# GpSimd adds squared norms for half of the columns, 18 early tiles, the last inverses ahead of the last index search, the entry's products on GpSimd

## The chip, the cores and the metric

The kernel runs on one core of a Trainium2 chip. The metric is the device time of one execution in microseconds (us). The engines are TensorE (PE in the profile), VectorE (DVE), ScalarE (ACT), GpSimd (POOL) and SyncE (SP), which issues most DMAs.

## The reference, cut to what matters

Four graph layers are applied in turn to x (4096 x 128) with one dense adjacency adj (4096 x 4096), each as `x = x + layer(max(layernorm(x), 0), adj)`. The two places that the change touches are the hyperbolic transform ahead of the first product with adj, and the nearest-neighbour search of the last layer:

```python
# layer 0, ahead of adj @ xt
mx = h @ weight.T                      # norms of h and mx, and mx . bias, enter mobius_matvec / mobius_add
res = proj(mobius_matvec(weight, h)); h = proj(mobius_add(res, hyp_bias)); xt = logmap0(h)
...
# layer 3
z = leaky_relu(_lap_mul(A, x) @ W1 + b1)
d2 = sq[:, None] + sq[None, :] - 2.0 * (z @ z.T)
S = exp(-sqrt(max(d2, 0) + 1e-10) / 2)
S = where(ranks(S) < 4, S, 0.0)        # the four nearest of each row
out = _lap_mul(S + A, x) @ W2 + b2
```

## The kernel before, in words

Rows are in 32 tiles of 128. Each layer's product with adj is two "sweeps" (one for each half of 2048 output columns) over 32 tiles of adj, 1 MB each from HBM. Most tiles are split into a high and a low part (ScalarE writes `hi`, VectorE `lo`) and multiplied in three passes; the tiles of `WHOLE`, and all of the last layer's, go as float32 in one. Each engine's instructions stand in the order of the code; semaphores tie the engines together.

**Entry.** VectorE takes the statistics of each half of x, ScalarE writes `rows` (h), TensorE transposes h and multiplies it (mx). ScalarE sums the squares of mx (both halves) and of h (second half, `hh1`). VectorE multiplies and sums the squares of h (`hh0`, `hh_sum0`), and for each half mx times the bias (`mb`, `mb_sum`). From `floor` on, some fifty small VectorE steps work out scales `a_out` and `c_out`. ScalarE then writes c times the bias in quarters (`cb_q`), and VectorE writes the operand in quarters of four tiles; the first sweep's TensorE work waits for `out0`, all 16 tiles of the half.

**Ball epilogues.** After sweeps 0 and 1 the accumulated half is turned back to row order by `mix_quarter`, a multiplication by the identity.

**Search.** For each row tile k TensorE computes distances to all 4096 columns in four chunks c of two banks; each bank takes four matmuls, of which the last (`two_rows`, L1299) adds the squared norms of the columns. ScalarE's `leave(k)` moves each chunk to SBUF (L782) into one of three buffers `dist`, free once tile k-3 is ranked. VectorE's `rank(k)` takes the eight largest (L1141) and their indices (L1143). Per group g of four row tiles: `weigh` and `root` (ScalarE), `invert` (VectorE, L1148) and `settle` (GpSimd, L1214 to L1224), which scales the group's operand rows. GpSimd runs `settle(g)` as soon as group g is ready. `AFTER` says behind which k TensorE puts an "early" tile of the last layer's product; `whole(s, t)` waits for `settle` of the group of t. The early ones (`EARLY`) are accumulated during the search, the rest (`LATE`) behind it.

**Tail.** SyncE stores the settled rows to HBM. When all are stored, GpSimd issues 128 indirect DMAs (four for each k, L1243) that fetch neighbour rows; ScalarE scales them, VectorE adds them, TensorE adds the sums in (`near_quarter`) between the late tiles. The last copies of ScalarE (L793) are behind its last scaling in its program.

Of the kernel before, what the change touches and what calls it, by code (L numbers as in the profile page):

```python
# [26 lines left out]
EARLY = 14  # L27
DISTS = 3
NEAR = 8
# [30 lines left out]
for _s in range(LAST):  # L60
# [5 lines left out]
WEIGHT = {"ball": "ident", "swish": "swish", "swish_norm": "swish", "columns": "out",  # L66
# [10 lines left out]
        "v": [n + "0" for n in NORM_V] + [n + "1" for n in NORM_V]  # L77
        + ["hT_00", "hT_10", "hT_20", "hT_30", "hh0", "hh_sum0", "hT_01", "hT_11", "hT_21", "hT_31"]
        + ["mb0", "mb_sum0", "mb1", "mb_sum1", "floor", "h_clip"]
        + ["h_" + n for n in ARTANH_V]  # L80
        + ["hn_inv", "arg", "arg2", "cap", "mx_inv", "q", "q_sq", "x2", "xy", "xy1", "top", "left", "x2y2",
           "den", "den_floor", "den_inv", "top_q", "a", "c", "ax2", "cxy", "m_half", "m_part", "cc", "m_sum",
           "m_guard", "m_floor", "m_clip"]
        + ["m_" + n for n in ARTANH_V] + ["m_inv2", "m_scale", "a_out", "c_out", "out0", "out1"],
        "a": ["std0", "h_00", "h_10", "h_20", "h_30", "std1", "h_01", "h_11", "h_21", "h_31",
              "mx_sq0", "hh1", "mx_sq1", "norms", "h_ln", "tanh", "m_norm", "m_ln"]
        + [f"cb_{q}{h}" for h in range(2) for q in range(4)],
        "p": [f"{n}_{q}{h}" for h in range(2) for n in ("hT", "mx") for q in range(4)]},
# [79 lines left out]
AFTER = {8 + (23 * n) // EARLY: t for n, t in enumerate(EARLY_TILES)}  # L168
assert len(AFTER) == EARLY and all(k < NK and settled_in(t) <= (k - 8) // GROUP for k, t in AFTER.items())
# [9 lines left out]
NEAR_IN = {13: (0, 0), 19: (0, 1), 25: (0, 2), 30: (0, 3), 36: (1, 0), 41: (1, 1), 47: (1, 2)}  # L179
FOLD_IN = 34  # L180
# [24 lines left out]
def graph_layers(nc, x, adj, adj_t, w_ball_t, b_ball, w_swish, b_swish, w_in, w_out, w_embed, b_embed,  # L205
# [40 lines left out]
    with ExitStack() as ctx:  # L246
# [16 lines left out]
        weights = {n: sb("weight_" + n, [P, P]) for n in ("ident", "ball", "swish", "in", "out", "embed", "last")}  # L263
        bias = {n: sb("bias_" + n, [P, P]) for n in ("swish", "embed", "last")}
        ball_bias = sb("ball_bias", [P, P])
        bias["ball"] = ball_bias
        bb = sb("bb", [P, 8])
        stats = sb("stats", [P, NK, 6])
        SMALL = 37
        sm = sb("sm", [P, SMALL, NK])  # L270
        col_part = sb("col_part", [P, 2, NK])
        row_part = sb("row_part", [P, 2, NK])
        deg, pos, one, inv_sum = (sb(n, [P, NK]) for n in ("deg", "pos", "one", "inv_sum"))
# [3 lines left out]
        sq_part = sb("sq_part", [HK, 2, 2, P], F32R)  # L277
        near_w = sb("near_w", [P, NK, TOPK])
        pairs = sb("pairs", [P, 2, GROUP, 2])
# [46 lines left out]
        def sink(i):  # L326

            return hi[:, i, :]
# [14 lines left out]
        step = {"v": sem("v_step"), "a": sem("a_step"), "p": sem("p_step")}  # L343
        setup_v, setup_a, setup_g = sem("setup_v"), sem("setup_a"), sem("setup_g")
# [3 lines left out]
        neg_done = sem("neg_done")  # L348
        biased = sem("biased")
# [49 lines left out]
        def wait_operand(eng, s, g):  # L399

            half = g // (NG // 2)
            if s < 2:
                wait(eng, "v", 0, f"out{half}")
# [34 lines left out]
        def pair(n):  # L438

            return ps[:, 2 * pair_of(n):2 * pair_of(n) + 2, :]  # L440

# [134 lines left out]
        def _(act):  # L576
# [6 lines left out]
            def w(i):  # L583

                return sm[:, i, :]
# [119 lines left out]
            def enter():  # L705
# [12 lines left out]
                for h in range(2):  # L718
                    if h == 1:
                        for _ in square_sums(0, "hh1", by_tile(sink(2)), half_of(rows, 1), half_of(w(9), 1)):  # L720
                            pass
# [3 lines left out]
                wait(act, "v", 0, "hh_sum0")  # L725
# [49 lines left out]
            def leave(k):  # L775

                for c in range(4):
                    n = 4 * k + c
                    act.wait_ge(zz_done, n + 1)
                    if c == 0 and k >= DISTS:  # L780
# [3 lines left out]
                                         bias=neg_sq[:, k:k + 1], scale=2.0).then_inc(zz_out, 1)  # L784

# [76 lines left out]
        def _(dve):  # L862
# [5 lines left out]
            def w(i):  # L868
                return sm[:, i, :]
# [12 lines left out]
            def norm_stats(e, tiles, v, when, part=""):  # L882
# [13 lines left out]
                yield next(when, None)  # L896
                wait(dve, "a", e, "std" + part)
# [43 lines left out]
            def enter():  # L941
# [6 lines left out]
                pad = [flat(half_of(operand[0], h)) for h in range(2)]  # L948
                for h in range(2):
# [3 lines left out]
                    if h == 0:  # L953
                        did(0, "hh0", nc.vector.tensor_tensor(by_tile(pad[0]), half_of(rows, 0), half_of(rows, 0), ALU.mult))
                        did(0, "hh_sum0", row_sum(half_of(w(9), 0), by_tile(pad[0])))
                for h in range(2):
                    wait(dve, "a", 0, f"mx_sq{h}")
                    did(0, f"mb{h}", nc.vector.tensor_tensor(by_tile(pad[h]), nat(h), per_feature(ball_bias), ALU.mult))
                    did(0, f"mb_sum{h}", row_sum(half_of(w(13), h), by_tile(pad[h])))
# [12 lines left out]
                did(0, "q", nc.vector.tensor_tensor(w(28), w(27), w(28), ALU.mult))  # L972
                did(0, "q_sq", nc.vector.tensor_tensor(w(29), w(28), w(28), ALU.mult))
# [29 lines left out]
                for h in range(2):  # L1003
# [6 lines left out]
                    did(0, f"out{h}", ins)  # L1010
# [181 lines left out]
            for g in range(NG - 1, NSG):  # L1192
                invert(g)
# [9 lines left out]
        def _(pool):  # L1203
# [6 lines left out]
            def settle(g):  # L1210
# [22 lines left out]
            for g in range(NSG):  # L1233
                settle(g)
                if g < 2:
                    add_bias(g)
# [214 lines left out]
```

## Time and profile before

| | us |
|---|---|
| median of 3 runs (lowest to highest) | 1718.38 (1717.37 to 1721.18) |
| the profiled execution | 1718.54 |
| its span, first to last instruction | 1716.7 |
| busy: TensorE, VectorE, ScalarE, GpSimd | 1627.1, 1350.0, 1133.7, 157.6 |

The span is read in three pieces: the entry until the first product with adj at 66 us, the sweeps until about 1220 us, then the search until about 1536 us and the tail. A row of a timeline gives start, duration, engine, line, operation, result<-operands, shape, count, and in brackets the idle time ahead of it and who ended it.

### The profile page before, as it was taken

Reading aid. Unit: us, or ns where it says so; the run is one execution under the profiler, and the core shown is the slowest. Engines: PE = TensorE matmul, PEld = TensorE weight load, DVE = VectorE, ACT = ScalarE, POOL = GpSimd, SP = SyncE. Lnnn points to the kernel's source line nnn. Section 1 sums busy time; section 2 is a strip of 40 time slices with the busy share of each in tenths; the row PEclk is TensorE's granted clock in tenths of the full one; section 3 lists DMA queues with packets and bytes.
Section 4 is the critical chain, followed back from the end, with each engine's and each line's share of the span. In section 5 each row is a group of like instructions: output and inputs, shape, how many; then the busy total and the mean of one; then the engine's idle time right before and its main releaser. Section 6 shows DMA issues by size and latency. Waiting matters only on the chain.

```text
span 1716.7 us, 19445 instructions
## 1 busy us (share of the span) xinstructions
PE 1627.1 (95%) x6698; PEld 1204.5 (70%) x6698; DVE 1350.0 (79%) x1154; ACT 1133.7 (66%) x1341; POOL 157.6 (9%) x206
## 2 busy tenths in 40 slices
PE   3499899999999999999999999999998999999998
PEld 3277686777878787777788787877775767754454
DVE  6687888878888988888888889888699999971122
ACT  7777977777767878777776676767564555552232
POOL 0000000000000000000000000000001110027775
PEclk9699999999999999999999999999999999999999
DMA  5298896989889898999888897979201212239997
GB/s 189 99 379 332 318 382 230 337 322 346 339 318 367 299 386 297 370 326 368 329 323 338 315 374 260 381 279 348 75 0 49 80 54 76 80 105 341 346 320 241
DMA packets 76318, 460.02 MB, mean 268 GB/s; under 512 B 9361, under 2 KB 19025, under 8 KB 22097
## 3 DMA queue, kind: packets, MB, share of 16 engines
q1 hardware_dynamic: 72144, 450.62, 71.1%
q0 software_dynamic: 4096, 8.40, 1.4%
q8 instruction: 45, 0.74, 0.2%
q14 instruction: 33, 0.26, 0.0%
HBM read 454.75 MB, written 4.19 MB: 267 GB/s over the span
## 4 chain that ended last, share of the span: by engine, by line
PE 67%; DVE 12%; ACT 6%; POOL 5%; DMA 5%; issue 4%; ACTq 0%; POOLq 0%; DVEq 0%; SPq 0%
PE ps L1380 51%; POOL operand L1243 5%; DVE lo L924 4%; PE ps L1317 3%; PE ps L1295 3%; PE ps L1297 3%; PE ps L1257 3%; PE ps L1296 2%; PE ps L1299 2%; DMA operand<-rows,sm 2%; DVE sm L1143 2%; DVE sm L1141 2%; DMA raw<-adj_t 2%; DMA raw<-adj 1%; ACT hi L686 1%
## 5 line engine op out<-in xcount | busy, mean ns | idle before, releaser
L924 DVE TENSOR_TENSOR lo<-raw,hi 128x2048 fp32r<-128x2048 f32 x345 | 789.5, 2291 | 147.7 <-PE ps L1380 105.5
L1380 PE MATMUL ps<-hi,split_x 128*128 128x512 f32 x2896 | 722.0, 391 | 0.0
L1380 PEld LDWEIGHTS ps<-hi,split_x 128*128 128x128 f32 x2896 | 546.2, 189 | 119.1
L686 ACT CAST hi<-raw 128x2048 fp32r<-128x2048 f32 x230 | 438.0, 1913 | 155.6 <-DMA raw<-adj_t 138.2
L1380 PE MATMUL ps<-lo,split_x 128*128 128x512 f32 x1448 | 407.2, 403 | 19.8 <-DVE lo L924 16.9
L1380 PEld LDWEIGHTS ps<-lo,split_x 128*128 128x128 f32 x1448 | 259.1, 188 | 110.5 <-issue 49.0
L683 ACT ACTIVATE hi<-raw 128x2048 fp32r<-128x2048 f32 x123 | 235.6, 1917 | 73.9 <-DMA raw<-adj 41.0
L1317 PE MATMUL ps<-raw,operand 128*128 128x512 f32 x472 | 208.2, 597 | 6.5 <-issue 6.5
L1317 PEld LDWEIGHTS ps<-raw,operand 128*128 128x128 f32 x472 | 89.6, 192 | 111.5 <-issue 110.4
L1214 POOL TENSOR_TENSOR pairs<-near_w 128x8 f32<-128x8 f32 (+2 forms) x9 | 1.8, 200 | 1428.4 <-ACT near_w L768 1428.4
L1243 POOL DMA_INDIRECT operand<-rows,sm x128 | 121.9, 952 | 41.1 <-issue 36.3
L756 ACT ACTIVATE operand<-operand,near_w 128x128 f32<-128x128 f32 x128 | 40.9, 390 | 124.2 <-DMA operand<-rows,sm 124.2
L1127 DVE TENSOR_TENSOR operand<-operand 128x256 f32<-128x256 f32 x32 | 13.7, 428 | 138.8 <-ACT operand L756 138.8
L1295 PE MATMUL ps<-hi 128*128 128x512 f32 x256 | 108.3, 423 | 3.6 <-ACT work L782 1.4
L1297 PE MATMUL ps<-hi 128*128 128x512 f32 x256 | 102.0, 399 | 0.0
L1296 PE MATMUL ps<-hi 128*128 128x512 f32 x256 | 101.0, 394 | 0.0
L1299 PE MATMUL ps<-lo,two_rows 128*128 128x512 f32 x248 | 96.7, 390 | 0.0
L782 ACT ACTIVATE operand<-ps,neg_sq 128x1024 f32<-128x1024 f32 x44 | 48.8, 1116 | 56.1 <-PE ps L1299 52.0
L1380 PE MATMUL ps<-raw,operand 128*128 128x512 f32 x112 | 51.6, 609 | 32.0 <-DVE operand L1008 32.0
L782 ACT ACTIVATE work<-ps,neg_sq 128x1024 f32<-128x1024 f32 x44 | 48.7, 1115 | 42.5 <-PE ps L1299 42.4
L782 ACT ACTIVATE raw<-ps,neg_sq 128x1024 f32<-128x1024 f32 x40 | 44.4, 1115 | 35.0 <-PE ps L1299 34.2
L1168 DVE TENSOR_TENSOR split_x<-operand,split_x 128x512 fp32r<-128x512 f32 x95 | 65.1, 685 | 0.3
(213 smaller groups left out, 1306.1 us busy)
## 6 DMA issues: line engine op xcount, KB each, us to landing
raw<-adj_t SPq DMA_DIRECT2D x354, 1024.0 KB, 5.1
raw<-adj SPq DMA_DIRECT2D x64, 1024.0 KB, 5.3
kept<-adj_t SPq DMA_DIRECT2D x5, 1024.0 KB, 9.5
operand<-rows,sm POOLq DMA_INDIRECT x128, 4.4
out<-res SPq DMA_DIRECT2D x8, 256.0 KB, 4.5
rows<-operand SPq DMA_DIRECT2D x7, 256.0 KB, 5.6
rows<-operand SPq DMA_DIRECT2D x1, 192.0 KB, 2.0
ball_bias<-b_ball SPq DMA_DIRECT2D x1, 64.0 KB, 3.0
```

Source lines behind the costliest of these rows:

```text
L683: nc.scalar.activation(hi[:, n % HI, :], tile, ACT.Identity, accum_out=sums[:, half, bass.ds(t + BODY * i, 1)]).then_inc(hi_ready, 1)
L686: nc.scalar.copy(hi[:, n % HI, :], tile).then_inc(hi_ready, 1)
L782: nc.scalar.activation(dist[k % DISTS][:, c * 2 * BANK:(c + 1) * 2 * BANK], pair(n).rearrange("p b n -> p (b n)"), ACT.Identity, bias=neg_ ...
L924: nc.vector.tensor_tensor(lo[:, n % LO, :], loaded(s, t), hi[:, n_hi % HI, :].bitcast(F32), ALU.subtract).then_inc(lo_ready, 1)
L1168: nc.vector.tensor_tensor(split_x[:, n % 2, :, 1, :], operand[src][:, bass.ds(GROUP * g + BODY * i, GROUP), :], split_x[:, n % 2, :, 0, :] ...
L1243: nc.gpsimd.indirect_dma_start(near_rows[:, k % NEAR, t, :], None, rows_dram, bass.IndirectOffsetOnAxis(ap=top_at[:, k, t:t + 1], axis=0)) ...
L1295: nc.tensor.matmul(bank, z_lo, zT[:, 0, cols], start=True, stop=False)
L1296: nc.tensor.matmul(bank, z_hi, zT[:, 1, cols], start=False, stop=False)
L1297: nc.tensor.matmul(bank, z_hi, zT[:, 0, cols], start=False, stop=False)
L1299: ins = nc.tensor.matmul(bank, two_rows[:], sq_row[:, cols], start=False, stop=True)
L1317: ins = nc.tensor.matmul(ps[:, 4 * half + b, :], operand[src][:, t, :], loaded(s, t)[:, b * BANK:(b + 1) * BANK], start=(t == FIRST[half]) ...
L1380: ins = nc.tensor.matmul(ps[:, 4 * half + b, :], w, tile[:, b * BANK:(b + 1) * BANK], start=(t == 0 and j == 0), stop=True, skip_group_che ...
```

## The change

GpSimd computes h times h and h times (W^T b), and VectorE only sums them; TensorE first makes W^T b (`bw_parts`, `bw`), since mx . b = h . (W^T b). ScalarE's `hh1` and VectorE's `hh0`, `mb0`, `mb1` are gone. The operand's quarters release the first sweep's banks one by one. In the ball epilogues the identity product becomes a transpose. In the search, from tile 6 on, the two_rows matmuls of chunks 0 and 1 are left out, and GpSimd adds `sq_wide` (the doubled squared norms, spread over the partitions once after tile 4) to those 2048 columns in SBUF; `rank` waits for it. GpSimd's `settle` is cut in two: `total(g)` behind the adds of the k with k % 4 = 2, `settle(g-1)` behind those with k % 4 = 0. There are 18 early tiles instead of 14. `add_bias` moves ahead of the adds. The last two `invert` move ahead of the last L1143. The diff shows, in order: the constants, TensorE's rule for chunks 0 and 1, ScalarE's copy behind `leave(4)` and its wait ahead of `norms`, VectorE's `rank(k)`, GpSimd's two functions and its loop, and TensorE's ball epilogue and first product tile. Small tensors share space with `sq_wide` (not shown).

```diff
-EARLY = 14
+EARLY = 18
+SPREAD_AT, ADD_FROM, ADDED = 4, 6, 2
-NEAR_IN = {13: (0, 0), 19: (0, 1), 25: (0, 2), 30: (0, 3), 36: (1, 0), 41: (1, 1), 47: (1, 2)}
-FOLD_IN = 34
+NEAR_IN = {13: (0, 0), 19: (0, 1), 25: (0, 2), 30: (0, 3), 35: (1, 0), 40: (1, 1), 45: (1, 2)}
+FOLD_IN = 33
...
+        def added_later(k, c):
+            return k >= ADD_FROM and c < ADDED
...
+                if k == SPREAD_AT:
+                    act.wait_ge(sq_spread, 1)
+                    nc.scalar.activation(sq_wide[:], acc(0), ACT.Copy, scale=2.0).then_inc(sq_kept, 1)
...
-                wait(act, "v", 0, "hh_sum0")
+                wait(act, "v", 0, "hh_sum1")
                 did(0, "norms", nc.scalar.activation(sm[:, 11:13, :], sm[:, 9:11, :], ACT.Sqrt))
...
+                if k >= ADD_FROM:
+                    dve.wait_ge(sq_added, ADDED * (k - ADD_FROM + 1))
                 nc.vector.max(top[:, k, :], dist[k % DISTS]).then_inc(ranked, 1)
+                if k == NK - 1:
+                    for g in range(NG - 1, NSG):
+                        invert(g)
...
+            def enter_products():
+                pool.wait_ge(setup_g, 4)
+                pad = [half_of(operand[0], h) for h in range(2)]
+                for h in range(2):
+                    wait(pool, "a", 0, f"h_3{h}")
+                    if h == 1:
+                        wait(pool, "v", 0, "hh_sum0")
+                    nc.gpsimd.tensor_tensor(pad[0], half_of(rows, h), half_of(rows, h), ALU.mult).then_inc(squared, 1)
+                    wait(pool, "v", 0, "hb_sum0" if h == 1 else "bw")
+                    nc.gpsimd.tensor_tensor(pad[1], half_of(rows, h), per_feature(bias_row), ALU.mult).then_inc(squared, 1)
...
+            def add_squares(k):
+                if k == ADD_FROM:
+                    pool.wait_ge(sq_kept, 1)
+                for c in range(ADDED):
+                    cols = slice(2 * BANK * c, 2 * BANK * (c + 1))
+                    pool.wait_ge(zz_out, 4 * k + c + 1)
+                    nc.gpsimd.tensor_tensor(dist[k % DISTS][:, cols], dist[k % DISTS][:, cols], sq_wide[:, cols], ALU.add
+                                            ).then_inc(sq_added, 1)
+            for k in range(ADD_FROM, NK):
+                add_squares(k)
+                g = k // GROUP - 1
+                if k % GROUP == 2:
+                    total(g)
+                if k % GROUP == 0 and g >= 1:
+                    settle(g - 1)
+            settle(NG - 2)
+            for g in range(NG - 1, NSG):
+                total(g)
+                settle(g)
...
+                        ins = nc.tensor.transpose(nat(half)[:, k, :], by_tile(yT)[:, k, :], weights["ident"][:])
...
+                            if s == 0 and t == 0:
+                                wait(pe, "v", 0, f"out_{b}0")
```

The `AFTER` table follows from `EARLY`: early tiles stood behind k = 8, 9, 11, 12, 14, 16, 17, 19, 21, 22, 24, 26, 27, 29, and now stand behind k = 8, 9, 10, 11, 13, 14, 15, 16, 18, 19, 20, 22, 23, 24, 25, 27, 28, 29. The one behind k = 16 is tile 8 (group 2), behind k = 20 tile 12 (group 3), behind k = 24 tile 16 (group 4).

The entry on VectorE, from the scale of the second half (SCALAR_TENSOR_TENSOR 128x16) to the first step that follows the norms (128x64), before:

```order
L898 RECIPROCAL sm<-sm 128x16
L899 SCALAR_TENSOR_TENSOR sm<-sm 128x16
L952 COPY work<-ps 128x512 x4
L954 TENSOR_TENSOR operand<-operand 128x2048
L876 TENSOR_REDUCE sm<-operand 128x16
L952 COPY work<-ps 128x512 x4
L958 TENSOR_TENSOR operand<-ps,ball_bias 128x2048
L876 TENSOR_REDUCE sm<-operand 128x16
L958 TENSOR_TENSOR operand<-ps,ball_bias 128x2048
L876 TENSOR_REDUCE sm<-operand 128x16
L961 TENSOR_SCALAR sm<-sm 128x64
```

The same stretch of VectorE in the changed kernel:

```order
L926 COPY near_w<-ps 128x128
L928 RECIPROCAL sm<-sm 128x16
L929 SCALAR_TENSOR_TENSOR sm<-sm 128x16
L988 COPY work<-ps 128x512 x4
L899 TENSOR_REDUCE sm<-operand 128x16
L988 COPY work<-ps 128x512 x4
L899 TENSOR_REDUCE sm<-operand 128x16 x2
L994 TENSOR_SCALAR sm<-sm 128x64
```

The three products have left VectorE, and one of the four sums stands later, behind `q`.

GpSimd in the search before, for one group (of four row tiles): the three small steps of the total, the scale, and the four operand rows.

```order
L1214 TENSOR_TENSOR pairs<-near_w 128x8
L1216 TENSOR_TENSOR gs<-pairs 128x4
L1218 TENSOR_TENSOR gs<-gs,deg 128x4
L1220 TENSOR_TENSOR gs<-dlast,droot 128x4
L1224 TENSOR_SCALAR operand<-operand,gs 128x128 x4
```

GpSimd in the changed kernel from k = 14 to k = 17 (the 128x1024 rows are the adds of a tile's chunks 0 and 1):

```order
L1296 TENSOR_TENSOR raw<-raw,sq_wide 128x1024 x2
L1266 TENSOR_TENSOR pairs<-near_w 128x8
L1268 TENSOR_TENSOR gs<-pairs 128x4
L1270 TENSOR_TENSOR gs<-gs,deg 128x4
L1296 TENSOR_TENSOR operand<-operand,sq_wide 128x1024 x2
L1296 TENSOR_TENSOR work<-work,sq_wide 128x1024 x2
L1276 TENSOR_TENSOR gs<-dlast,droot 128x4
L1280 TENSOR_SCALAR operand<-operand,gs 128x128 x4
L1296 TENSOR_TENSOR raw<-raw,sq_wide 128x1024 x2
```

Between the total and the scaling of a group now stand the adds of two row tiles, the second of them k = 16 itself.

The end of the search on VectorE before:

```order
L1141 MAX sm<-work 128x8
L1143 MAX_INDEX sm<-sm,work 128x8
L1148 RECIPROCAL dlast<-gs 128x3
L1148 RECIPROCAL dlast<-gs 128x1
```

And in the changed kernel:

```order
L1178 MAX sm<-work 128x8
L1188 RECIPROCAL dlast<-gs 128x3
L1188 RECIPROCAL dlast<-gs 128x1
L1183 MAX_INDEX sm<-sm,work 128x8
```

The last two inverses have moved ahead of the index search of k = 31.

## Rows read from the trace of the kernel before

**Rows 1.** The page's first line.

```profile
span 1716.7 us, 19445 instructions
```

**Rows 2.** Timeline of the entry.

```profile
14.95 6.26 ACT L713 ACTIVATE operand<-res,sm 128x128 f32<-128x128 f32 x16 [0.60 <-DVE sm L899]
...
21.70 0.18 DVE L899 SCALAR_TENSOR_TENSOR sm<-sm 128x16 f32<-128x16 f32 x1
...
41.63 2.29 DVE L958 TENSOR_TENSOR operand<-ps,ball_bias 128x2048 f32<-128x2048 f32 x1 [4.47 <-ACT hi L615]
...
43.96 2.29 DVE L876 TENSOR_REDUCE sm<-operand 128x16 f32<-128x2048 f32 x1
...
46.28 0.20 DVE L961 TENSOR_SCALAR sm<-sm 128x64 f32<-128x64 f32 x1
...
61.23 4.55 DVE L1008 SCALAR_TENSOR_TENSOR operand<-ps,sm,work 128x128 f32<-128x128 f32 x16 [1.42 <-ACT work L742]
...
66.00 15.62 PE L1380 MATMUL ps<-raw,operand 128*128 128x512 f32 x32 [31.95 <-DVE operand L1008]
```

**Rows 3.** Chain that ended last, entry: start, us, what.

```profile
28.22 4.25 ACT hi L615 x32
```

**Rows 4.** Groups by form on GpSimd: busy us, mean ns | idle before.

```profile
L1243 POOL DMA_INDIRECT operand<-rows,sm x128 | 121.9, 952 | 41.1 <-issue 36.3 <-DMA rows<-operand 2.4 <-DVE kept L1129 0.9
L1224 POOL TENSOR_SCALAR operand<-operand,gs 128x128 f32<-128x128 f32 x32 | 18.8, 602 | 0.9
L1231 POOL TENSOR_TENSOR res<-res,bias_last 128x2048 f32<-128x2048 f32 x2 | 9.1, 4564 | 0.0
...
L1220 POOL TENSOR_TENSOR gs<-dlast,droot 128x4 f32<-128x4 f32 x7 | 1.4, 198 | 67.5 <-DVE dlast L1148 67.5
```

**Rows 5.** Timeline, GpSimd in the search.

```profile
1338.71 4.62 POOL L1231 TENSOR_TENSOR res<-res,bias_last 128x2048 f32<-128x2048 f32 x1
```

**Rows 6.** Timeline, VectorE at that time.

```profile
1340.45 4.42 DVE L1143 FIND_INDEX8 sm<-sm,raw 128x8 uint32<-128x4096 f32 x1
```

**Rows 7.** Chain that ended last, sweeps 1 and 2.

```profile
162.74 3.57 PE ps L1257 x32
...
265.42 3.58 PE ps L1257 x32
```

**Rows 8.** Timeline, TensorE, transposes of the embed epilogue.

```profile
1168.47 1.91 PE L1268 MATMUL ps<-weight_ident,operand 128*128 128x128 f32 x16
```

**Rows 9.** Chain that ended last, search: two early tiles.

```profile
1333.15 3.43 PE ps L1317 x8
1344.00 3.43 PE ps L1317 x8
```

**Rows 10.** Timeline, TensorE: first early tile, first late tiles.

```profile
1301.28 5.49 PE L1317 MATMUL ps<-raw,operand 128*128 128x512 f32 x8 [6.52 <-issue]
...
1524.44 17.33 PE L1317 MATMUL ps<-kept,operand 128*128 128x512 f32 x40
```

**Rows 11.** Timeline, ScalarE: last chunk of tile k = 12.

```profile
1344.04 1.11 ACT L782 ACTIVATE operand<-ps,neg_sq 128x1024 f32<-128x1024 f32 x1 [0.74 <-PE ps L1299]
```

**Rows 12.** Timeline, TensorE behind a wait in sweep 2.

```profile
276.40 1.17 PE L1380 MATMUL ps<-lo,split_x 128*128 128x512 f32 x4 [1.96 <-DVE lo L924]
277.41 3.49 PE L1380 MATMUL ps<-hi,split_x 128*128 128x512 f32 x8
```

**Rows 13.** Windows: us, then busy us (instructions) of PE, PEld, DVE, ACT, POOL, granted clock, DMA, GB/s.

```profile
1301.00:1307.00 6.00, 5.72 (x10) 2.69 (x11) 5.97 (x3) 0.00 (x0) 4.66 (x2) 0.67 0.00 1
```

**Rows 14.** Chain that ended last, last index search.

```profile
1531.83 4.50 DVE sm L1143 x2
```

**Rows 15.** Timeline, ScalarE, last table load of the search.

```profile
1533.90 1.28 ACT L773 ACT_TABLE_LOAD   x1
```

**Rows 16.** Timeline, GpSimd, last total and first gather.

```profile
1538.50 0.19 POOL L1214 TENSOR_TENSOR pairs<-near_w 128x2 f32<-128x2 f32 x1
...
1543.05 1.18 POOL L1243 DMA_INDIRECT operand<-rows,sm  x1 [2.42 <-DMA rows<-operand]
```

More of the change, by code:

```diff
@@ L262, in graph_layers, with before_search @@
         split_x = sb("split_x", [P, 2, GROUP, 2, P], F32R)
[L263 to L266, printed above, removed]
+        sq_wide = sb("sq_wide", [P, HALF])
+        taken = [0]
+        def before_search(cols, rows=P):
+            first, taken[0] = taken[0], taken[0] + cols
+            assert taken[0] <= HALF
+            return sq_wide[0:rows, first:first + cols]
+        weights = {n: sb("weight_" + n, [P, P]) for n in ("ident", "last")}
+        weights.update({n: before_search(P) for n in ("ball", "swish", "in", "out", "embed")})
+        bias = {"last": sb("bias_last", [P, P])}
+        bias.update({n: before_search(P) for n in ("swish", "embed", "ball")})
+        ball_bias = bias["ball"]
         bb = sb("bb", [P, 8])
[L268 to L269 removed]
+        stats = before_search(6 * NK).rearrange("p (k s) -> p k s", s=6)
+        SMALL = 35
+        above = [before_search(NK) for _ in range(2)]
         sm = sb("sm", [P, SMALL, NK])
[L271 to L273 removed]
+        col_part, row_part = (before_search(2 * NK).rearrange("p (h k) -> p h k", h=2) for _ in range(2))
+        deg = sb("deg", [P, NK])
+        pos, one, inv_sum = (before_search(NK) for _ in range(3))
         droot, dinv = sb("droot", [P, NK]), sb("dinv", [P, NK])
@@ L402, in wait_operand @@
             if s < 2:
-                wait(eng, "v", 0, f"out{half}")
+                wait(eng, "v", 0, f"out_{g % (NG // 2)}{half}")
                 return
@@ L583, in w @@
             def w(i):
[L585 removed]
+                return sm[:, i, :] if i < SMALL else above[i - SMALL]
             def begin(e):
@@ L953, in enter @@
                     if h == 0:
[L954 to L959, printed above, removed]
+                        summed("hh_sum0", half_of(w(9), 0), 0)
+                summed("hb_sum0", half_of(w(13), 0), 1)
+                summed("hh_sum1", half_of(w(9), 1), 2)
                 wait(dve, "a", 0, "norms")
@@ L1296, in distances @@
                     nc.tensor.matmul(bank, z_hi, zT[:, 1, cols], start=False, stop=False)
-                    nc.tensor.matmul(bank, z_hi, zT[:, 0, cols], start=False, stop=False)
-                    if k > 0:
+                    ins = nc.tensor.matmul(bank, z_hi, zT[:, 0, cols], start=False, stop=added_later(k, c))
+                    if k > 0 and not added_later(k, c):
                         ins = nc.tensor.matmul(bank, two_rows[:], sq_row[:, cols], start=False, stop=True)
@@ L1301, in distances, with spread_squares @@
                     ins.then_inc(zz_done, 1)
+            def spread_squares():
+                pe.wait_ge(zz_out, 4 * SPREAD_AT - 2)
+                for b in range(4):
+                    ins = nc.tensor.matmul(ps[:, b, :], two_rows[:], sq_row[:, b * BANK:(b + 1) * BANK], start=True, stop=True)
+                ins.then_inc(sq_spread, 1)
             def first_squares(c):
@@ L1339, in _ @@
             pe.wait_ge(mix_in, 32)
+            pe.wait_ge(setup_v, 4)
+            nc.tensor.transpose(ps[:, 0, 0:P], weights["ball"][:], weights["ident"][:])
+            steps.did(0, "bw_parts", nc.tensor.transpose(ps[:, 1, 0:P], ball_bias[:], weights["ident"][:]))
+            wait(pe, "v", 0, "bw_parts")
+            steps.did(0, "bw", nc.tensor.matmul(ps[:, 4, 0:P], ball_b, ball_w, start=True, stop=True))
             for h in range(2):
+                if h == 1:
+                    wait(pe, "v", 0, "bw")
                 for q in range(4):
```

81 lines of the change are left out of this document (52 added, 29 removed).

## The prediction

> **What bounds the kernel now.** The profiled execution took 1718.54 us, of which the span is 1716.7 [rows 1]; the median of the runs shown is 1718.38, so the sum is made against 1718.54 and the two agree to 0.2 us. What this kernel's measurement can tell from no change is about 0.2%, or 3.4 us. I read the page first, then the chain of work that ended last, then timelines of the stretches that the change touches.
>
> In the entry TensorE has nothing to do for the product with adj until 66.00 us, and waits there for VectorE's operand [rows 2]. Ahead of that VectorE is late: ScalarE's last sum of squares releases it at 41.6, it then still multiplies (2.29) and sums (2.29), and the long row of small steps starts at 46.28 [rows 2]. Behind the entry everything up to the search is driven by semaphores from one tile to the next, so I let a shift of the first product pass through.
>
> In the search the beat is TensorE's from the first early tile on. Two early tiles with one row tile's distances between them start 10.85 us apart, and an early tile takes 3.43 [rows 9], so a row tile's 32 matmuls take 7.42, or 0.232 each. From the end of the first early tile (1301.3 + 5.3 = 1306.6) to the first late one at 1524.4 [rows 10] there are 23 row tiles (170.7) and 13 early tiles (44.6): 215.3 of 217.8 us. VectorE's maximum and index search (4.50 [rows 14]) take some 8.9 us a tile, so it is close behind, and waits for TensorE's work. What is left, 2.5 us, are short waits of TensorE for ScalarE, when `weigh` or `root` stands ahead of `leave(k+1)`.
>
> The tail is GpSimd's: 128 gathers of 0.95 us with 0.3 between them [rows 4], 160 us in a row from 1543.05 [rows 16], and 173.6 us from the first gather to the end of the span. TensorE's 50 late tiles of 3.43 from 1524.44 on, with some 10 us of small products between them, are finished at nearly the same time (1706), so neither alone would shorten the tail.
>
> **Entry.** ScalarE's half 0 of h is ready at 14.95 + 6.26 = 21.21 [rows 2]. GpSimd's four products then run one behind the other. The nearest row is its sum of two 128x2048 tiles, 4.56 [rows 4]. ScalarE loses `hh1`: from 28.2 to 41.6 stand three sums of squares, two of them 4.25 [rows 3], so it is worth 4.9.
> No row shows a GpSimd product beside a VectorE step that takes two operands from SBUF, and the first product (21.3 to 25.9) begins 0.4 us ahead of just such a step, the scale of the second half at 21.70 [rows 2]. Cheap end: they run side by side. The products end at 25.9, 30.5, 35.1, 39.7; VectorE sums the third until 37.4, and `floor` starts at 37.9 instead of 46.3, 8.4 us earlier. Dear end: the scale waits for the product's end. ScalarE's second half starts 4.2 us later and ends at 32.4, its two sums end at 40.9; products two, three, four end at 30.5, 37.1, and (behind the sum `hb_sum0`, until 37.4) 42.1; `floor`, which waits likewise, starts at 42.1, 4.2 us earlier. The nearest row of the two running together is the search, where VectorE's index search took its usual 4.42 beside a GpSimd sum of 4.62 [rows 5, 6], but that reads one large tile. As the scale's two operands are what the rows don't cover, I take the dear end and keep the other as a rival.
> The Trainium skill, "SBUF — State Buffer", section on the engine side and its ports, says that a VectorE instruction with two SBUF inputs and a GpSimd instruction that reads SBUF share a port pair, and that the later one is fully blocked. By that rule the entry gets the dear end, and by plain reading of rows 5 and 6 the cheap one; the search would be free by both.
> On either end the last sum (2.29) now stands behind `q` on the path: minus 6.1 or minus 1.9. Then the quarters: VectorE's 16 operand steps take 4.55 from 61.23 [rows 2], and TensorE can start behind the first four, at 62.4 instead of 66.0, with the first product's banks (at its pace at the start, 32 matmuls in 15.6 us, some 1.2 us a bank) keeping step with the quarters. That is 3.5. **Entry: minus 5.4 (cheap end minus 9.6).** W^T b is hidden: its copies stand where VectorE waits for ScalarE's root.
>
> **Ball epilogues.** The identity products are on the chain twice with 32 instructions, 3.57 and 3.58 us [rows 7]; a transpose is one instruction for a tile, 16 for 1.91 with their drain [rows 8]. At 0.112 an instruction 1.8 is saved each time: **minus 3.6**. Bounds: 0 if loads of adj end the next waits instead, and 3.6.
>
> **Search.** The 23 row tiles behind the first early tile lose four matmuls each: 92 x 0.232 = **minus 21.3**. Four more early tiles lie in it: 4 x 3.43 = **plus 13.7**. The first early tile stays where it is, since it waits for group 0, which needs the ranking of tile 6, VectorE's, not TensorE's. The spreading after tile 4 lies in the time where TensorE and ScalarE are three tiles ahead.
> The adds: between GpSimd's 4.56 for 2048 columns and 0.2 for four [rows 4] lies 2.4 for 1024. If a row tile starts at S, its first chunk is out of TensorE at S + 1.4 (six matmuls); ScalarE needs 0.2 and 1.12 [rows 11], so the adds run from S + 2.8 to S + 7.6, and the last chunk is out at S + 6.5 + 1.3 = S + 7.8. They are hidden, with 0.2 to spare.
> But `settle(g-1)` now stands behind the adds of k = 16, 20, 24, and the early tile behind the same k needs just that group (tile 8 group 2, tile 12 group 3, tile 16 group 4). Before, GpSimd had nothing ahead of it and waited for VectorE's inverse [rows 4]. Now the scale (0.3) and four rows (2.4) run from S + 7.6 to S + 10.4, while TensorE is there at S + 6.5. It waits 4.0 us three times, and all queued behind is TensorE's: the next distances, and so ScalarE and VectorE: **plus 11.9**. At k = 8 it waits anyway; k = 12 and 28 have no such tile.
> Behind such waits TensorE runs slower for a while. Behind 1.96 us idle, eight matmuls took 3.49 [rows 12] against 8 x 0.232 = 1.9, some 1.5 more; behind 6.52 idle the early tile took 5.49 [rows 10] against 3.43, 1.9 more with the drain of the last matmul taken off. The granted clock was 0.67 between 1301 and 1307 [rows 13], part of the time 1.2 GHz and part 2.4. Three times 1.5: **plus 4.5** (bounds 0 and 6).
> `weigh` behind k = 26 and k = 30 has no early tile to hide it: with its table load (1.28, as [rows 15]) and three small steps the next chunk is out of ScalarE 4.5 us behind TensorE's last, which has done two chunks in 2.8 by then: 1.7 twice, against 2.5 of such waits before: **plus 0.8**. TensorE is thus through at plus 9.6, and so is the last maximum, 7.4 us behind it as before.
>
> **End of the search.** Before: maximum done at 1531.83, index search 4.50 [rows 14], inverse, settle, the last group's total from 1538.50, first gather 1543.05 [rows 16]: 11.2. Now the inverse follows the maximum: settle until plus 2.3 (1538.50 less the index search), total until 3.05; ScalarE's table is loaded at 1535.2 [rows 15], 3.35; root and inverse until 3.75, then the old 3.4 to the gather: 7.15. **Minus 4.1.** The index search ends 3.8 us later; only the gather of k = 31 needs it, 155 us on. Late tiles are 46, so TensorE gains 13.7 there and loses 9.6; GpSimd alone sets the tail.
>
> **Sum.** Minus 5.4, minus 3.6, plus (minus 21.3 + 13.7 + 11.9 + 0.8 + 4.5 = 9.6), minus 4.1 = minus 3.5: 1715.0 us.
>
> **Rivals.** (a) *VectorE and GpSimd don't block each other in the entry*: 4.2 less, 1710.8. For it rows 5 and 6; against it that the scale reads two operands in SBUF. Chance 0.22. The rule of the Trainium skill quoted above speaks against this one.
> (b) *The waits at k = 16, 20, 24 are cheaper*: without the slower clock 1710.5; if the settle came in time at all, 16.4 less, about 1699, with VectorE's 8.9 a tile as the next bound. Chance 0.13.
> (c) *Slower*: GpSimd's add is longer than 2.4 in this loop. Each microsecond more on one add lengthens each of the three waits by 2 us, 6 in all, since both adds lie ahead of the settle. From 3.6 us an add the kernel is slower by over 0.2% (1715.0 + 7 = 1722); at 4 us 1725. For it only that no row has this shape; against it the two sizes around it. Chance 0.10.
> (d) *The forecast*, with the transposes' 3.6 or the clock's 4.5 off by a few: 0.55, 1711 to 1719 by itself.
>
> **How the numbers follow.** Faster is (a), (b) and not quite half of (d), whose centre stands just at the bound of 1714.9: 0.22 + 0.13 + 0.21. Slower: most of (c), 0.08. Same: the rest, 0.36. The range takes in (a), the cheap clock of (b), and the dear side of (d): 1709 to 1720, leaving out the full case of (b) and most of (c).
>
> **What would show it.** Entry: the first product with adj at 60.6 (56.4 in (a)), the scale of the second half ending at 26 instead of 21.9. Search: 28 matmuls in 6.5 us; TensorE idle for some 4 us behind k = 16, 20, 24, ended by GpSimd, and slow matmuls behind it; no such wait behind k = 12 or 28; GpSimd's 128x1024 adds at 2.4. End: first gather 7.1 us behind the last maximum. The prediction is wrong if those waits are absent or the adds are not hidden.

## The result, and the profile after

The changed kernel takes 1698.01 us (median of four executions, 1693.73 to 1699.17) against 1718.52 for the kernel before: ratio 0.987, 95% interval 0.9851 to 0.9889. The forecast was 1715.0 with a range of 1709 to 1720, so the time lies outside it, on the fast side. The profiled execution took 1693.73 us, 24.8 less than the one of before; it is the fastest of its four, and the medians differ by 20.5. Stage times below are those of the two profiled executions.

**A correction to the text ahead of the prediction.** It says that the `AFTER` table follows from `EARLY`, and lists the places that the old formula gives for 18 tiles. That is wrong. The change writes the table out, and I had overlooked this part of the diff:

```diff
-AFTER = {8 + (23 * n) // EARLY: t for n, t in enumerate(EARLY_TILES)}
-assert len(AFTER) == EARLY and all(k < NK and settled_in(t) <= (k - 8) // GROUP for k, t in AFTER.items())
+AFTER = dict(zip((9, 10, 11, 12, 13, 14, 15, 17, 18, 19, 21, 22, 23, 25, 26, 27, 28, 30), EARLY_TILES))
+assert len(AFTER) == EARLY and all(settled_in(t) <= (k - 9) // GROUP for k, t in AFTER.items())
```

No early tile stands behind k = 8, 16, 20 or 24, and each has one more k between it and its group's scaling (k - 9 in the rule instead of k - 8). The three waits that the forecast charged for have no place to arise in this kernel, nor has the old one at k = 8 [rows 10]. The prediction itself names the absence of those waits as a sign of being wrong.

First the page of the changed kernel: its first line, and TensorE's and GpSimd's busy time.

```profile
span 1691.9 us, 19257 instructions
...
PE 1602.6 (95%) x6570; PEld 1181.5 (70%) x6570; DVE 1348.8 (80%) x1155; ACT 1131.6 (67%) x1310; POOL 297.3 (18%) x262
```

The entry, timeline, which answers to [rows 2], and TensorE's first product with adj.

```profile
21.36 3.60 POOL L1256 TENSOR_TENSOR operand<-operand 128x2048 f32<-128x2048 f32 x1 [19.89 <-ACT sm L733]
21.86 3.13 DVE L929 SCALAR_TENSOR_TENSOR sm<-sm 128x16 f32<-128x16 f32 x1 [0.19 <-DVE sm L928]
24.92 4.53 POOL L1258 TENSOR_TENSOR operand<-operand,near_w 128x2048 f32<-128x2048 f32 x1
25.03 6.26 ACT L736 ACTIVATE operand<-res,sm 128x128 f32<-128x128 f32 x16 [3.72 <-DVE sm L929]
...
36.77 4.50 POOL L1258 TENSOR_TENSOR operand<-operand,near_w 128x2048 f32<-128x2048 f32 x1 [1.79 <-DVE sm L899]
40.24 1.08 DVE L994 TENSOR_SCALAR sm<-sm 128x64 f32<-128x64 f32 x1 [1.23 <-ACT sm L746]
...
59.66 15.51 PE L1477 MATMUL ps<-raw,operand 128*128 128x512 f32 x32 [23.39 <-DVE operand L1042]
```

The scale at 21.86 takes 3.13 us instead of 0.18 and ends with GpSimd's product (21.36 + 3.60 = 24.96); the step at 40.24 takes 1.08 instead of 0.20 and ends with the product of 36.77 (41.27). ScalarE's second half starts at 25.03. TensorE's first product with adj is at 59.66 instead of 66.00.

The first and the last maximum of the search, before:

```profile
1236.27 4.43 DVE L1141 MAX8 sm<-operand 128x8 f32<-128x4096 f32 x1 [7.79 <-ACT operand L782]
...
1527.40 4.40 DVE L1141 MAX8 sm<-work 128x8 f32<-128x4096 f32 x1
```

And after:

```profile
1226.70 4.43 DVE L1178 MAX8 sm<-operand 128x8 f32<-128x4096 f32 x1 [7.77 <-ACT operand L802]
...
1505.00 4.41 DVE L1178 MAX8 sm<-work 128x8 f32<-128x4096 f32 x1
```

Between the second and the last maximum of the changed kernel VectorE has four idle times, these three and 0.31 us ahead of the last maximum:

```profile
1431.63 0.18 DVE L1188 RECIPROCAL dlast<-gs 128x4 f32<-128x4 f32 x1 [0.86 <-ACT gs L793]
1468.26 0.18 DVE L1188 RECIPROCAL dlast<-gs 128x4 f32<-128x4 f32 x1 [1.02 <-ACT gs L793]
1486.78 4.43 DVE L1178 MAX8 sm<-raw 128x8 f32<-128x4096 f32 x1 [0.62 <-ACT raw L802]
```

It idles 2.8 us in 278. TensorE's list of waits in the search (us in total, times, longest) has three, all for ScalarE and none for GpSimd's scaling; below it the first early tile (`whole` is L1405 here):

```profile
PE ps L1376 <- ACT operand L802: 2.0, 1, 2.0
PE ps L1376 <- ACT raw L802: 1.6, 1, 1.6
PE ps L1376 <- ACT work L802: 1.3, 1, 1.3
```

```profile
1295.43 3.60 PE L1405 MATMUL ps<-raw,operand 128*128 128x512 f32 x8
```

The first early tile stands behind no wait, and runs at 3.60, not 5.49 as in [rows 10]. GpSimd at k = 16, where the forecast put a wait of 4.0 us, and VectorE beside it:

```profile
1361.71 4.77 POOL L1296 TENSOR_TENSOR work<-work,sq_wide 128x1024 f32<-128x1024 f32 x2 [5.25 <-ACT work L802]
1366.43 0.21 POOL L1276 TENSOR_TENSOR gs<-dlast,droot 128x4 f32<-128x4 f32 x1
1366.74 2.35 POOL L1280 TENSOR_SCALAR operand<-operand,gs 128x128 f32<-128x128 f32 x4
```

```profile
1359.78 4.40 DVE L1178 MAX8 sm<-operand 128x8 f32<-128x4096 f32 x1
...
1364.29 4.42 DVE L1183 FIND_INDEX8 sm<-sm,operand 128x8 uint32<-128x4096 f32 x1
```

Scaling does stand behind the adds, as the forecast said; nobody waits for it. An add takes 2.4 us, also as forecast, and the maximum and the index search keep their 4.40 and 4.42 beside it. The end of the search, VectorE and then GpSimd, which answers to [rows 14] and [rows 16]:

```profile
1509.33 0.16 DVE L1188 RECIPROCAL dlast<-gs 128x3 f32<-128x3 f32 x1
1513.05 0.16 DVE L1188 RECIPROCAL dlast<-gs 128x1 f32<-128x1 f32 x1 [3.56 <-ACT gs L793]
```

```profile
1511.60 0.20 POOL L1266 TENSOR_TENSOR pairs<-near_w 128x2 f32<-128x2 f32 x1
...
1516.63 1.18 POOL L1321 DMA_INDIRECT operand<-rows,sm  x1 [2.45 <-DMA rows<-operand]
```

From the last maximum's end (1509.33, where the inverse starts) to the first gather it is 7.3 us instead of 11.2.

| stage, us | before | after | moved by | forecast |
|---|---|---|---|---|
| first product with adj at | 66.00 | 59.66 | -6.3 | -5.4 |
| first maximum at, so the sweeps too | 1236.27 | 1226.70 | -9.6 in all | -9.0 in all |
| start of the first to start of the last maximum | 291.13 | 278.30 | **-12.8** | **+9.6** |
| last maximum's end to first gather | 11.2 | 7.3 | -3.9 | -4.1 |
| first gather to the end | 173.65 | 175.27 | +1.6 | 0 |

The rows sum to -24.7, the two executions differ by 24.8. One row is far off, by 22.4 us. That the second row meets its forecast is in part luck: in the runs below with the change's entry and ball epilogues the first maximum stands between 1225.49 and 1235.24.

The tail's plus is in the last matmuls. All 128 gathers take 160.6 us from the first one's start to the last one's end in both kernels; from there to the end of the span it is 13.1 us before and 14.7 after. In the changed kernel TensorE has run out of late tiles and waits for ScalarE's last copies (L816, which was L793):

```profile
1680.57 4.61 PE L1338 MATMUL ps<-weight_last,work 128*128 128x128 f32 x24 [10.60 <-ACT work L816]
```

The same 24 matmuls took 2.94 us before, behind an idle time of 0.92. The granted clock over the five us from 1680.5 on is 0.64:

```profile
1680.50:1685.50 5.00, 4.93 (x29) 4.94 (x30) 2.53 (x10) 0.98 (x3) 0.00 (x0) 0.64 0.12 37
```

### The profile page after: what moved, and what is told of

Its sections match the earlier page's. It is cut to its first block, busy times and chain, and to the rows that moved or that the text cites. A ratio compares the mean times of both kernels' runs of the same rounds, so it can differ in the third digit from the quotient of the medians.

```text
span 1691.9 us, 19257 instructions
## 1 busy us (share of the span) xinstructions
PE 1602.6 (95%) x6570; PEld 1181.5 (70%) x6570; DVE 1348.8 (80%) x1155; ACT 1131.6 (67%) x1310; POOL 297.3 (18%) x262
## 4 chain that ended last, share of the span: by engine, by line
PE 60%; DVE 15%; ACT 7%; POOL 6%; DMA 5%; issue 5%; ACTq 0%; POOLq 0%; DVEq 0%; SPq 0%
PE ps L1477 45%; POOL operand L1321 6%; DVE lo L954 6%; PE ps L1405 4%; PE ps L1376 3%; PE ps L1378 3%; PE ps L1377 3%; DMA raw<-adj_t 2%; DVE sm L1178 2%; PE ps L1338 2%; DMA raw<-adj 2%; DVE sm L1183 2%; ACT hi L709 2%; DVE res L1054 2%; PE ps L1380 1%
## 5 line engine op out<-in xcount | busy, mean ns | idle before, releaser
L1287 POOL TENSOR_TENSOR res<-res,bias_last 128x2048 f32<-128x2048 f32 x2 | 9.2, 4606 | 1177.7 <-DVE neg_sq L1226 1177.7
L1405 PE MATMUL ps<-raw,operand 128*128 128x512 f32 x472 | 206.8, 592 | 0.0
L1405 PEld LDWEIGHTS ps<-raw,operand 128*128 128x128 f32 x472 | 89.1, 190 | 102.6 <-issue 100.9
L1376 PE MATMUL ps<-hi 128*128 128x512 f32 x256 | 112.3, 439 | 5.7 <-ACT operand L802 2.0
L1378 PE MATMUL ps<-hi 128*128 128x512 f32 x256 | 101.9, 398 | 0.0
L1377 PE MATMUL ps<-hi 128*128 128x512 f32 x256 | 101.1, 395 | 0.0
L1376 PEld LDWEIGHTS ps<-hi 128*128 128x128 f32 x256 | 48.6, 190 | 28.5 <-ACT operand L802 4.7
```

What stands on the lines that cost most here:

```text
L1376: nc.tensor.matmul(bank, z_lo, zT[:, 0, cols], start=True, stop=False)
L1377: nc.tensor.matmul(bank, z_hi, zT[:, 1, cols], start=False, stop=False)
L1378: ins = nc.tensor.matmul(bank, z_hi, zT[:, 0, cols], start=False, stop=added_later(k, c))
L1405: ins = nc.tensor.matmul(ps[:, 4 * half + b, :], operand[src][:, t, :], loaded(s, t)[:, b * BANK:(b + 1) * BANK], start=(t == FIRST[half]) ...
```

## The experiments

The sweeps between the entry and the search are the same code in all runs of the changed program (e5 aside), but from the first product with adj to the first maximum they took from 1165.0 to 1174.6 us (1177.6 in e5), and the kernel before ranged from 1715 to 1730 beside these runs. So each run is read by its stages, and the median only confirms. "Search" is the time from the start of the first to the start of the last maximum, in the profiled execution, of which there is one a run.

| run | edit | search | median us | ratio to before, 95% |
|---|---|---|---|---|
| the change again | none | 278.39 | 1694.4 | 0.9833 (0.9811 to 0.9856) |
| e1 | the formula's table | 303.51 | 1724.25 | 1.0007 (0.9992 to 1.0021) |
| e2 | e1, scaling ahead of the adds | 286.22 | 1706.11 | 0.9891 (0.987 to 0.9912) |
| e3 | first early tile behind k = 8 | 284.06 | 1701.82 | 0.9874 (0.9853 to 0.9895) |
| e4, twice | product behind the scale | 278.32, 278.33 | 1692.73, 1693.08 | 0.9835 (0.9812 to 0.9858), 0.9843 (0.9825 to 0.986) |
| e5 | ball: identity products | 276.80 | 1701.73 | 0.988 (0.9857 to 0.9903) |
| e6 | inverses last | 278.29 | 1702.65 | 0.9891 (0.9869 to 0.9912) |
| e7 | no adds | 295.09 | 1711.4 | 0.9953 (0.9938 to 0.9967) |
| e8 | e4 and 16 early tiles | 275.02 | 1691.91 | 0.9835 (0.982 to 0.9849) |
| e9 | 14 early tiles | 275.02 | 1693.08 | 0.9835 (0.982 to 0.985) |
| e10 | before, first early tile at k = 9 | 283.22 | 1711.85 | 0.9956 (0.994 to 0.9971) |

**The changed kernel again.** 

> The changed kernel once more, as the basis for the others on this chip. Both theories: 1698 us, 0.987 of the kernel before; in the search no wait of TensorE longer than 2 us.

The search is as expected: TensorE's longest wait is 2.0 us. The median is 3.6 us under the expected 1698, so much do medians of one kernel differ. This run is the basis for the others.

**e1: the table that the forecast described.**

```diff
-AFTER = dict(zip((9, 10, 11, 12, 13, 14, 15, 17, ...), EARLY_TILES))
+AFTER = {8 + (23 * n) // EARLY: t for n, t in enumerate(EARLY_TILES)}
```

> The changed kernel with the early tiles behind k = 8, 9, 10, 11, 13, 14, 15, 16, 18, 19, 20, 22, 23, 24, 25, 27, 28, 29, as the prediction described them. Theory A (the prediction's mechanism was right, and only the table it was applied to was wrong): TensorE idles some 4 us at k = 16, 20 and 24 and some 5 to 6 us at k = 8, each ended by GpSimd, with slow matmuls behind it; the search is 18 to 23 us longer than in the changed kernel and the time is 1715 to 1718 us, the predicted 1715.0 among them. Theory B (such waits are cheap, since TensorE has slack against VectorE's 8.86 us a tile): at most 7 us longer, 1699 to 1705 us.

The gain is gone: 1724.25 us, search 25.1 us longer than in the change, and 12.4 longer than before, where the forecast had 9.6. TensorE's list of waits (us in total, times, longest), two lines of it:

```profile
PE ps L1405 <- POOL operand L1280: 10.3, 3, 3.4
PE ps L1405 <- issue: 6.5, 1, 6.5
```

And its early tiles behind k = 16, 20 and 24:

```profile
1379.90 5.35 PE L1405 MATMUL ps<-raw,operand 128*128 128x512 f32 x8 [3.43 <-POOL operand L1280]
...
1421.90 6.53 PE L1405 MATMUL ps<-raw,operand 128*128 128x512 f32 x8 [3.43 <-POOL operand L1280]
...
1465.09 5.40 PE L1405 MATMUL ps<-raw,operand 128*128 128x512 f32 x8 [3.43 <-POOL operand L1280]
```

Three waits of 3.43 where the forecast had 4.0, ended by the scaling, at the three places named; the fourth, of 6.5, is the old one at k = 8. Behind each of the three the matmuls are slow, 5.35 to 6.53 instead of 3.60. The granted clock over 8 us, from two to three us behind the start of each, in the columns of [rows 13]:

```profile
1382.00:1390.00 8.00, 8.00 (x27) 5.05 (x27) 5.02 (x3) 2.24 (x2) 2.12 (x1) 0.92 0.43 135
1425.00:1433.00 8.00, 8.00 (x25) 4.88 (x24) 4.05 (x1) 2.23 (x2) 1.94 (x1) 0.84 0.38 131
1467.00:1475.00 8.00, 8.00 (x27) 5.00 (x26) 5.21 (x3) 2.23 (x2) 1.88 (x1) 0.90 0.40 131
```

VectorE, which idles nowhere so long in the change, then has nothing to rank:

```profile
1393.03 4.43 DVE L1178 MAX8 sm<-raw 128x8 f32<-128x4096 f32 x1 [5.97 <-ACT raw L802]
...
1436.21 4.43 DVE L1178 MAX8 sm<-operand 128x8 f32<-128x4096 f32 x1 [7.16 <-ACT operand L802]
...
1478.26 4.43 DVE L1178 MAX8 sm<-work 128x8 f32<-128x4096 f32 x1 [6.02 <-ACT work L802]
```

The time is 6 us above the expected band. The search accounts for 25.1 of the 29.9 between the medians; the profiled execution also has slower sweeps (first maximum at 1232.76), which the table cannot touch. So even for its own table the forecast was too low: it had 3.5 us less than before, and e1's median is 1.7 more than that of before. Against the forecast's terms its profiled execution is 2.8 us longer in the search, 3.1 in the tail (176.70 us, with the slow last matmuls), 5.0 in the sweeps and 0.5 in the entry.

**e2: the scaling ahead of the adds.** e1's table, and in GpSimd's loop:

```diff
-                add_squares(k)
                 g = k // GROUP - 1
-                if k % GROUP == 2:
-                    total(g)
                 if k % GROUP == 0 and g >= 1:
                     settle(g - 1)
+                add_squares(k)
+                if k % GROUP == 2:
+                    total(g)
```

> The table as in the run before, and in GpSimd's loop the scaling of group g-1 moved ahead of the adds of the tile with k % 4 = 0. Theory A: the three waits at k = 16, 20, 24 vanish, the one at k = 8 stays, 1702 to 1706 us. Rival (18 early tiles packed two and three in a row crowd TensorE, whatever GpSimd does): within 3 us of the run before, about 1715 us.

The search loses 17.3 of the 25.1 us; the forecast had priced the three waits with the slow matmuls at 16.4. The time is at the upper end of theory A's band (1706). TensorE's only wait for a scaling is the one at k = 8:

```profile
1300.26 5.47 PE L1405 MATMUL ps<-raw,operand 128*128 128x512 f32 x8 [6.53 <-issue]
```

Crowding alone is refuted as the cause of e1's loss.

**e3: only the first early tile back behind k = 8.** (`(9, 10, ...)` becomes `(8, 10, ...)`.)

> The changed kernel with only the first early tile moved, from behind k = 9 to behind k = 8. Theory A: TensorE waits 5 to 6 us there for GpSimd's first scaling and its matmuls are slow behind it; as VectorE then has nothing to rank for a part of that time, the time rises by 3 to 7 us, to 1701 to 1705. Theory B: the three tiles that stand ready in ScalarE's buffers hide it, less than 1 us.

Search 5.7 longer. The wait is there. The profile names no releaser for it, but it ends with GpSimd's scaling of group 0 (1288.34 + 2.36 = 1290.70):

```profile
1288.34 2.36 POOL L1280 TENSOR_SCALAR operand<-operand,gs 128x128 f32<-128x128 f32 x4
```

```profile
1290.81 6.38 PE L1405 MATMUL ps<-raw,operand 128*128 128x512 f32 x8 [6.53 <-issue]
```

Idle time and slow matmuls are 9.3 us (6.53, and 6.38 less 3.60). That the search grows by only 5.7 fits the tiles that stand ready in the buffers.

**e4: GpSimd's first product behind VectorE's scale.**

```diff
                     wait(pool, "a", 0, f"h_3{h}")
+                    if h == 0:
+                        wait(pool, "v", 0, "shift1")
```

> The changed kernel with GpSimd's first product held until VectorE has written the scale of the second half. Theory A (VectorE and GpSimd block each other there): the scale is done at about 21.9 us instead of 25.0, ScalarE's second half starts 3 us earlier, and the first product with adj comes 2.5 to 3.5 us earlier, at 56.2 to 57.2; time 3 us less. Theory B (the order doesn't matter, later products collide all the same): within 1 us.

```profile
22.56 0.18 DVE L929 SCALAR_TENSOR_TENSOR sm<-sm 128x16 f32<-128x16 f32 x1 [0.20 <-DVE sm L928]
22.77 6.26 ACT L736 ACTIVATE operand<-res,sm 128x128 f32<-128x128 f32 x16 [0.76 <-DVE sm L929]
22.92 3.60 POOL L1258 TENSOR_TENSOR operand<-operand 128x2048 f32<-128x2048 f32 x1 [21.45 <-DVE sm L929]
```

The scale takes 0.18 again, and ScalarE's second half starts 2.3 to 3.0 us earlier (22.07 to 22.77 in the three runs with this order). The first product with adj came at 57.77 and 56.73 (57.59 in e8), against 59.66 to 61.18 in the nine runs with the old order (mean 60.5): some 3 us. Theory A holds for the stage, though two of the three are above its band of 56.2 to 57.2; in the medians it is 1 to 2 us and within the noise. The last product still holds up the 128x64 step, which takes 1.12 to 1.62 us in these runs.

**e5: the ball epilogues by identity products** (the branch with `transpose` taken out).

> The changed kernel with the two ball epilogues turned by matrix products with the identity again instead of transposes. Theory A: the chain gets 1.8 us longer twice, 3.6 us more from the swish sweeps on. Theory B (loads of adj end the next waits): less than 1 us more.

The first ball epilogue in the change, 16 transposes, and in e5, 32 matmuls:

```profile
156.01 1.91 PE L1336 MATMUL ps<-weight_ident,work 128*128 128x128 f32 x16
```

```profile
155.97 3.73 PE L1338 MATMUL ps<-weight_ident,work 128*128 128x128 f32 x32
```

That is 1.8 us, twice. From the first product with adj to the first of the swish epilogue it is 300.69 us (60.16 to 360.85), against 295.1 to 297.8, mean 296.4, in the eleven runs with transposes: 4.3 us more, which is for theory A. But the kernel before, with identity products too, has 299.07 and in e10 297.84, only 0.1 above the longest of the eleven. The median is up by 7.3, twice what theory A has; e5 had the longest sweeps of all. And its search is 1.5 us shorter with the same code, the one such difference among the six runs that share the change's search code (the change itself twice, e4 twice, e5, e6).

**e6: the last inverses last** (the `invert` loop moved from `rank` to behind the ranking, as before).

> The changed kernel with the last two inverses behind the last index search again. Theory A: from the end of the last maximum to the first gather 11.2 us instead of 7.3, and 3.9 us more in the time. Theory B (TensorE's late tiles set the end of the tail by now): less than 1.5 us more in the time.

```profile
1520.73 0.16 DVE L1185 RECIPROCAL dlast<-gs 128x3 f32<-128x3 f32 x1
1523.99 0.16 DVE L1185 RECIPROCAL dlast<-gs 128x1 f32<-128x1 f32 x1 [3.10 <-ACT gs L793]
```

The last maximum ends at 1516.3, the first gather starts at 1527.57: 11.3 us, 4.0 more. From there to the end it is 174.73 us, and 175.27 in the change, so it reaches the time. The median is up by 8; the rest fits the sweeps, which were slower in this run (first maximum at 1233.58).

**e7: TensorE adds all squares** (`ADDED = 0`).

> The changed kernel, its table of early tiles kept, with the squared norms of all columns added by TensorE as before, and nothing added by GpSimd. Theory A: TensorE sets the beat again, with 22 row tiles of 7.42 us and 18 early tiles of 3.43; the search is 18 to 22 us longer and the time is 1713 to 1717. Theory B (the missing wait at k = 8 is the gain, the adds matter little): at most 5 us longer.

Search 16.7 us longer, just under the band of theory A. TensorE's early tiles stand 10.85 us apart, as in [rows 9]:

```profile
1294.74 3.60 PE L1405 MATMUL ps<-raw,operand 128*128 128x512 f32 x8
1305.59 3.60 PE L1405 MATMUL ps<-raw,operand 128*128 128x512 f32 x8
```

**e8 and e9: fewer early tiles.** (`EARLY = 16` with e4's wait; `EARLY = 14` alone; the places of the small products and of `FOLD_IN` follow.)

> Candidate for a better version: the ordered entry of the run e4 and 16 early tiles instead of 18 (behind k = 9, 10, 11, 13, 14, 15, 17, 18, 19, 21, 22, 23, 25, 26, 27, 29). Theory A (TensorE idles 10.6 us near the end of the tail, and VectorE sets the beat of the search): the two late tiles fill idle time, and the search loses up to 3 us of short waits; 1689 to 1693 us. Theory B (late tiles delay the quarters that ScalarE copies at the end): 2 to 4 us more than with 18.

> The changed kernel with 14 early tiles, as many as before, none behind a k that is divisible by 4 (9, 10, 11, 13, 15, 17, 18, 19, 21, 23, 25, 26, 27, 29). Theory A (the adds alone, with the short table, give the gain of the search, and the four more early tiles are neither cost nor gain): the search within 3 us of the changed kernel's 278.3, and the time within 3 us of it unless TensorE's 50 late tiles end last; then up to 6 us more. Theory B (more early tiles are what pays): 5 to 14 us more.

In both the search is 275.02, VectorE's 31 tiles of 8.87 with no idle time at all. The tail is 176.5 and 173.8 us. Fourteen early tiles are no worse than eighteen. In e9 TensorE's wait near the end, 10.6 us in the change, is 2.69, the 24 matmuls behind it take 2.94, and the granted clock is 1.00:

```profile
1681.04 2.94 PE L1338 MATMUL ps<-weight_last,work 128*128 128x128 f32 x24 [2.69 <-ACT work L816]
```

```profile
1680.50:1685.50 5.00, 3.84 (x32) 3.65 (x32) 3.81 (x14) 2.04 (x5) 0.00 (x0) 1.00 0.17 52
```

> The ordered entry with 18 early tiles once more, to stand beside the two others on this chip: 1690 to 1695 us.

**e10: the kernel before with the table's first two places moved** (8, 9 become 9, 10).

> The kernel before with its first two early tiles one place later (behind k = 9 and 10 instead of 8 and 9) and nothing else changed. Theory A (part of the gain that the prediction missed is the wait for the first scaling, 6.5 us idle and 1.9 us of slow matmuls, which the changed table also avoids): by then GpSimd has scaled group 0, the wait is gone, and the search is 5 to 8 us shorter; 1712 to 1716 us. Theory B (TensorE stands there because ScalarE's buffers are full anyway, so that the wait costs nothing): less than 1.5 us.

7.9 us off the search, and 9 off the median, just under theory A's band, with none of the change's other parts. The first early tile runs without a wait:

```profile
1302.08 3.60 PE L1317 MATMUL ps<-raw,operand 128*128 128x512 f32 x8
```

## Why the prediction was wrong

**Entry, right.** Forecast minus 5.4, measured minus 6.3; but 59.66 is the earliest of nine runs, whose mean of 60.5 is minus 5.5. Of the two ends the dear one, blocking, is what happened, and e4 shows it by taking the overlap away. This is the rule of the Trainium skill, "SBUF — State Buffer", on the engine side and its ports: a VectorE instruction with two SBUF inputs and GpSimd's reads share a port pair, and the later one is fully blocked. The trace agrees: 3.13 instead of 0.18 us, ending with the product. The 128x64 step was held until the end of a product as well, though it reads a single tensor. The first product was priced at 4.56 and took 3.60, so the scale ended at 25.0 and not at 26; in the mean of the runs the first product with adj is no earlier for it. Rival (a) falls.

**Ball epilogues, right in direction.** Each epilogue's matmuls are 1.8 us shorter, as forecast. How much of the 3.6 us reaches the next stage is open: e5 says 4.3, the change against the kernel before 2.8 (299.07 and 296.22), and the mean of the eleven against e10 1.4, while equal code scatters by 2.7 us in this piece.

**The search, wrong, and this is the failed step.** The waits of 4.0 us three times at k = 16, 20, 24 (plus 11.9) with "Behind such waits TensorE runs slower for a while" (plus 4.5, 16.4 together), and "The first early tile stays where it is". None of these is in the changed kernel, whose longest wait of TensorE in the search is 2.0 us, for ScalarE. The mechanism was computed for a table that is not in the changed kernel. With that table (e1) the waits are there, 3.43 each, the slow matmuls too, and the search is 12.4 us longer than before (forecast 9.6); e2 removes them by the order of two calls and gets 17.3 back. The real table avoids them, and with them the old wait at k = 8, which e10 prices at 7.9 us in the kernel before and e3 at 5.7 in the changed one. In measured steps: plus 12.4 (before to e1), minus 17.3 (e1 to e2), minus 7.9 (e2 to the change, of which e3 shows 5.7 for k = 8) give the minus 12.8. The 2.8 us by which e1 is above the forecast's 9.6 were not traced. Rival (b) gave the whole case 1699 us and is the nearest to what came out, though I gave it a small part of 0.13: GpSimd's scaling comes in time because the readers stand one place later, which was written in the diff. That its 1699 meets the median of 1698.01 so closely is in part luck. It kept the wait at k = 8, so its search is 6.0 us longer than the measured one, and other executions of the changed kernel took 1693.7 to 1699.2.

**The adds, right in size.** 2.4 us each, as forecast, and hidden: from the second to the last maximum VectorE waits 2.8 us, by the profile none of it for GpSimd. They are worth 16.7 us with the change's table (e7). Rival (c) falls.

**The new bound, half seen.** The sum took TensorE for the beat throughout. Without the waits VectorE's 8.87 us a tile is the beat (e8, e9), which the forecast named only in rival (b). This also says where the four more early tiles went: they cost the search 3.3 us (278.3 against 275.0) and take late tiles from TensorE in a tail that GpSimd's gathers set. The adds with 14 early tiles do as well (e9).

**End, right; the tail missed.** Forecast minus 4.1, measured minus 3.9, e6 4.0 by itself. The tail's plus 1.6 wasn't forecast, though the same effect was charged in the search: with fewer late tiles TensorE runs out of work, and its last 24 matmuls are slow. In the three kernels with 14 early tiles (before, e10, e9) it idles 0.83 to 2.69 us there, the 24 take 2.94 each time, and the tail is 173.6 to 173.8 us. In the eleven runs with 16 or 18 it idles 6.4 to 14.5 us, they take 4.29 to 5.49, and the tail is 174.7 to 177.3.

**A better version?** e8 and e9 have a search 3.3 us shorter, e4 and e8 an entry 3 us shorter, and their medians are 1.3 to 2.5 us below that of the change run again (1694.4). But against the kernel before on their own chips their ratios are 0.9835 to 0.9843, the change's 0.9833, with intervals that overlap. The two stages are shorter; that the whole is faster isn't shown.

## What to carry to other kernels

A cost worked out for a wait is only as good as the order it is applied to: read the table itself, row by row, before pricing what stands behind it. When an engine's in-order queue gets new work ahead of a step that others wait for, move either the step or its reader by one place; here one place at k = 8 was worth 6 to 8 us, and three others 17. And once a second engine has become the beat, stop relieving the first: here work moved out of the tail left TensorE idle there, and its last matmuls slow.

## What the runs showed of the hardware

- GpSimd's product of a 128x2048 tile with itself took 3.60 us, with a second operand 4.50 to 4.56.
- VectorE's sum from SBUF (TENSOR_REDUCE, 2.29 us at 27.93) and its maximum and index search kept their times beside GpSimd's two-operand work; a 128x16 step with two SBUF operands lost 3 us, and a 128x64 step with one (TENSOR_SCALAR) took 1.08 to 1.86 us instead of 0.20, ending with GpSimd's product. Size did not decide here: the long instructions were the ones that were not held.
- Eight matmuls took 5.35, 6.53 and 5.40 us behind three equal idle times of 3.43 us; the granted clock over 8 us, from two to three us behind their start, was 0.92, 0.84 and 0.90. The size of this loss is not fixed by the length of the wait alone: in the tail the longest idle time (14.46 us, e6) had the smallest loss of the eleven (4.29 instead of 2.94 us), one of 9.98 us the largest (5.49).
- Identical sweeps differed by up to 9.6 us of 1170 from run to run, more than most single parts of this change are worth.
